# The variance terms of three layer norms move from VectorE to GpSimd

**Trace summary.** One profiled execution on the slowest core, in us unless ns is written; L12 is line 12 of the kernel. 1 busy time (PEld: TensorE's weight loads), 2 busy tenths in 40 slices (PEclk: granted clock), 3 DMA queues, 4 the chain that ended last, 5 costly groups with the idle time before them and its releaser, 6 DMA issues.

```text
span 247.8 us, 4637 instructions
## 1 busy us (share of the span) xinstructions
PE 231.9 (94%) x1549; PEld 131.4 (53%) x1549; DVE 162.5 (66%) x489; ACT 148.7 (60%) x300; POOL 99.2 (40%) x95
## 2 busy tenths in 40 slices
PE   7888699799999999999988999999899999999994
PEld 5566577476777775554433533543433445544442
DVE  2999457974899989999999792758123463113123
ACT  4879867872785857254545907493752745753650
POOL 4000253755662329345865344424227043143231
PEclk9999889756999999999999999999999999999999
DMA  7580000000000000019000932940910025700001
GB/s 191 137 292 24 0 0 3 0 3 0 4 1 0 3 3 0 3 39 220 1 3 13 244 89 62 229 89 4 219 37 0 0 46 123 178 4 16 16 3 32
DMA packets 15239, 14.42 MB, mean 58 GB/s; under 512 B 8528, under 2 KB 13680, under 8 KB 15088
## 3 DMA queue, kind: packets, MB, share of 16 engines
q1 hardware_dynamic: 14240, 13.56, 22.2%
q10 hardware_dynamic: 976, 0.57, 0.8%
HBM read 12.87 MB, written 1.25 MB: 57 GB/s over the span
## 4 chain that ended last, share of the span: by engine, by line
PE 68%; DVE 17%; ACT 7%; issue 6%; POOL 1%; POOLq 0%; DVEq 0%; ACTq 0%
PE ps L1265 21%; PE ps L1278 19%; ACT arena L596 3%; PE ps L1159 3%; PE ps L1136 3%; PE ps L1011 2%; PE ps L1170 2%; PE ps L1120 2%; PE ps L1198 2%; PE ps L1148 2%; DVE scaled L974 2%; DVE y L866 2%; DVE negmax L826 1%; DVE arena L735 1%; PE ps L1093 1%
## 5 line engine op out<-in xcount | busy, mean ns | idle before, releaser
L708 ACT ACTIVATE arena<-ps,cols 128x768 f32<-128x768 f32 (+1 forms) x80 | 73.5, 990 | 30.7 <-PE ps L1265 26.4
L1265 PE MATMUL ps<-xt,w 64*128 64x384 f32 (+1 forms) x320 | 66.2, 544 | 0.2 <-DVE mem L888 0.2
L1278 PE MATMUL ps<-arena,w 128*64 128x384 f32 (+1 forms) x320 | 62.1, 534 | 0.6 <-DVE scaled L974 0.6
L534 POOL TENSOR_TENSOR acc<-acc,scaled 128x384 f32<-128x384 f32 (+1 forms) x34 | 39.3, 1156 | 55.4 <-DVE scaled L974 54.5
L974 DVE SCALAR_TENSOR_TENSOR scaled<-ps,b_col,wide 128x384 f32<-128x384 f32 (+1 forms) x34 | 22.6, 670 | 47.5 <-PE ps L1278 47.5
L495 POOL TENSOR_TENSOR rstd<-vare,minus_half 128x6 f32<-128x6 f32 (+1 forms) x15 | 24.8, 1652 | 47.0 <-DVE vare L770 46.8
L1265 PEld LDWEIGHTS ps<-xt,w 64*128 64x128 f32 x320 | 28.9, 186 | 26.3 <-issue 10.8
L1278 PEld LDWEIGHTS ps<-arena,w 128*64 128x64 f32 x320 | 21.5, 136 | 37.0 <-issue 29.2
L522 POOL TENSOR_TENSOR cum<-cum,turn_n 128x544 f32<-128x544 f32 x8 | 10.9, 1360 | 11.2 <-DVE cum L870 11.2
L596 ACT ACTIVATE arena<-ps,negmax 72x144 f32<-72x144 f32 x32 | 11.7, 375 | 1.8 <-DVE negmax L826 1.6
L735 DVE SCALAR_TENSOR_TENSOR arena<-arena,cols 128x108 f32<-128x108 f32 (+1 forms) x36 | 9.0, 311 | 4.9 <-ACT arena L561 4.8
(11 more groups left out here) (167 smaller groups left out, 375.4 us busy)
## 6 DMA issues: line engine op xcount, KB each, us to landing
wide<-rows_of SPq DMA_DIRECT2D x24, 192.0 KB, 4.4
wide<-rows_of SPq DMA_DIRECT2D x16, 256.0 KB, 5.5
w<-in_w SPq DMA_DIRECT2D x1, 1024.0 KB, 5.3
h0s<-in_txt SPq DMA_DIRECT2D x1, 512.0 KB, 5.3
w<-in_w SPq DMA_DIRECT2D x1, 512.0 KB, 6.1
out<-res SPq DMA_DIRECT2D x4, 128.0 KB, 3.4
out<-res SPq DMA_DIRECT2D x5, 96.0 KB, 2.0
arena<-in_x_a SPq DMA_DIRECT2D x2, 144.0 KB, 3.7
```

What stands on the lines that cost most here:

```text
L534: pool.tensor_tensor(acc[:, g % 2, 0:128 * GW[g]], acc[:, g % 2, 0:128 * GW[g]], scaled[:, i % 2, 0:128 * GW[g]], ALU.add).then_inc(S["acc ...
L708: act.activation(hidden_e[:, i % HIDDEN, 0:2 * n].rearrange("p (h t) -> p h t", h=2), ps[:, b:b + 2, 0:n], ACT.Gelu, bias=col("b1", 2 * e ...
L1265: ins = pe.matmul(ps[:, bank("expert", i) + h, 0:n], w1[r, c:c + 128], xt[r, GC[g]:GC[g] + n], start=True, stop=True)
L1278: ins = pe.matmul(ps[64 * h:64 * h + 64, bank("expert_out", i), 0:n], w2[:, 2 * (i % E) + j, :], hidden_e[:, (2 * i + j) % HIDDEN, n * h:n ...
```

**Timings so far.**

- device time, median of 3 runs: 246.21 us (244.91, 246.21, 246.34)
- span of the profiled execution: 247.8 us
- busy: TensorE, VectorE, ScalarE, GpSimd: 231.9, 162.5, 148.7, 99.2 us
- chain that ended last: TensorE 68%, VectorE 17%, ScalarE 7%, issue 6%, GpSimd 1%
- VectorE, busy tenths in 40 slices: 2999457974899989999999792758123463113123
- GpSimd, busy tenths in 40 slices: 4000253755662329345865344424227043143231

**Reference program.**

```python
def _layernorm(x, axis=-1, eps=1e-05):
    m = jnp.mean(x, axis=axis, keepdims=True)
    v = jnp.var(x, axis=axis, keepdims=True)
    return (x - m) / jnp.sqrt(v + eps)
...
    mu = combined.mean(axis=-1, keepdims=True)
    var = ((combined - mu) ** 2).mean(axis=-1, keepdims=True)
    normed = (combined - mu) / jnp.sqrt(var + 1e-05) * ln_g + ln_b
    return x + normed @ Wo + bo
...
    h = jnp.concatenate([h, txt], axis=1)
    h = h + _L0_attn_ref(_layernorm(h, axis=-1), ...)
    h = h + _L0_ffn_ref(_layernorm(h, axis=-1), ...)
```

**Modification.** GpSimd now reads the six statistics of `bn_stats` itself, and forms the variance in five small operations, each but the first two waiting for the one before, ahead of its root. VectorE keeps `bn_stats` and, for kinds 0 and 2, the sum of the two means. `stat` and `mvar` get a buffer for each kind and group parity, with a wait on the root of two groups earlier. The stage lists are unchanged.

```diff
-        stat = sb("stat", [128, 2, 8, 6])
+        stat = sb("stat", [128, 3, 2, 8, 6])
...
             def root(kind, g):
-                pool.wait_ge(var_ok[kind], g + 1)
-                pool.tensor_tensor(rstd[:, kind, g % 2, 0:nb(g)], vare[:, kind, g % 2, 0:nb(g)],
-                                   minus_half[:, 0:nb(g)], ALU.pow).then_inc(rstd_ok[kind], 1)
+                n = nb(g)
+                st = stat[:, kind, g % 2, 0:n, :]
+                pool.wait_ge(stat_ok[kind], g + 1)
+                mv = mvar[:, kind, g % 2, 0:n]
+                pool.tensor_tensor(mv, st[:, :, 2], st[:, :, 5], ALU.add)
+                link(pool.tensor_tensor(mdif[:, 0:n], st[:, :, 1], st[:, :, 4], ALU.subtract))
+                link(pool.tensor_tensor(mdif[:, 0:n], mdif[:, 0:n], mdif[:, 0:n], ALU.mult))
+                link(pool.tensor_scalar(mdif[:, 0:n], mdif[:, 0:n], 16.0, 64 * EPS, ALU.mult, ALU.add))
+                link(pool.tensor_tensor(mv, mv, mdif[:, 0:n], ALU.add))
+                pool.tensor_tensor(rstd[:, kind, g % 2, 0:n], mv, minus_half[:, 0:n], ALU.pow)\
+                    .then_inc(rstd_ok[kind], 1)
...
             def moments(kind, g, src):
 
                 n = nb(g)
-                st = stat[:, g % 2, 0:n, :]
+                st = stat[:, kind, g % 2, 0:n, :]
+                if g >= 2:
+                    dve.wait_ge(rstd_ok[kind], g - 1)
                 for k in range(n):
-                    ins = dve.bn_stats(stat[:, g % 2, k, :], src[:, 64 * k:64 * k + 64])
-                link(ins)
-                total = msum[:, kind, g % 2, 0:n]
-                dve.tensor_tensor(total, st[:, :, 1], st[:, :, 4], ALU.add)
-                dve.scalar_tensor_tensor(out=mvar[:, 0:n], in0=st[:, :, 2], scalar=64 * EPS, in1=st[:, :, 5],
-                                         op0=ALU.add, op1=ALU.add)
-                link(dve.tensor_tensor(mdif[:, 0:n], st[:, :, 1], st[:, :, 4], ALU.subtract))
-                link(dve.scalar_tensor_tensor(out=msq[:, 0:n], in0=mdif[:, 0:n], scalar=16.0, in1=mdif[:, 0:n],
-                                              op0=ALU.mult, op1=ALU.mult))
-                dve.tensor_tensor(vare[:, kind, g % 2, 0:n], mvar[:, 0:n], msq[:, 0:n], ALU.add)\
-                    .then_inc(var_ok[kind], 1)
+                    ins = dve.bn_stats(st[:, k, :], src[:, 64 * k:64 * k + 64])
+                ins.then_inc(stat_ok[kind], 1)
+                if kind != 1:
+                    dve.wait_ge(stat_ok[kind], g + 1)
+                    link(dve.tensor_tensor(msum[:, kind, g % 2, 0:n], st[:, :, 1], st[:, :, 4], ALU.add))
```

More of the change, by code:

```diff
@@ L290, in fusion_block @@
         xt = sb("xt", [128, COLS])
-        stat = sb("stat", [128, 2, 8, 6])
+        stat = sb("stat", [128, 3, 2, 8, 6])
         msum = sb("msum", [128, 3, 2, 8])
         mdif = sb("mdif", [128, 8])
-        msq = sb("msq", [128, 8])
-        mvar = sb("mvar", [128, 8])
-        vare = sb("vare", [128, 3, 2, 8])
+        mvar = sb("mvar", [128, 3, 2, 8])
         rstd = sb("rstd", [128, 3, 2, 8])
@@ L357, in fusion_block @@
         wide_ld = [sem(f"wide_ld{q}") for q in range(E // 2)]
-        var_ok = [sem(f"var{k}") for k in range(3)]
+        stat_ok = [sem(f"stat{k}") for k in range(3)]
         centred = [sem(f"centred{k}") for k in range(3)]
```

**Effect.** The kernel now needs 1.7% more time.

Against four runs of the kernel before (median 246.28 us), four runs of the change had a median of 250.36 us (248.37 to 251.84): a ratio of the means of 1.0174, 95% interval 1.0107 to 1.0241. In a later set of runs, beside fresh runs of the kernel before (median 246.20 us), the same change took 249.02 us (median): a ratio of the means of 1.0064, interval 0.9985 to 1.0142. The ratios given for the experiments leave out a kernel's slowest runs and mix clock levels, so there too the times at equal clock decide. At equal clock the change costs 2.1 to 2.4 us, 0.8 to 1.0%.

What follows compares the result with a forecast made beforehand. VectorE and TensorE were taken to share the limit where the change acts. Of 2 us gain at most, 1.5 counted, less 0.7 for later roots: 0.8 us gained, 245.4 us predicted, range 243.2 to 248.2 us.

Steps and rivals of the forecast that it cites:

- the loss term of the sum: VectorE's waits for later roots: 0.4 us at 110.31 us, 0.1 at 172.37, 0.2 around 113; 0.7 us in all.
- The gain: VectorE relieved of about 0.5 us per norm, 7.5 us in all; on the path 2 us at most, 1.5 counted.
- The cost of one norm: Five dependent GpSimd operations ahead of each root, 0.2 us each with link: 1.0 to 1.2 us per norm.
- The places: Scaling at 110.31 us (0.4 us), normalisation at 172.37 us (0.1 us), queued roots around 113 us (0.2 us).
- the scaling that had been named with 0.4 us: Scaling at 110.31 us, without slack, directly following the next group's variance: would wait 0.4 us.
- the normalisation behind the queued roots: Queued roots around 113 us: may cost 0.2 us more.
- the last norm, at 171 us: Normalisation at 172.37 us, without slack: would wait 0.1 us.
- the predicted half microsecond: Each root ends about 0.5 us later: GpSimd gains 1.0 to 1.2 us per norm, 0.5 us left VectorE.
- The stretch before 104 us: About two norms before 46 us on the path; with two between 106 and 121 us, 2 us gained at most.
- The way in which it would turn out slower: GpSimd operations cost 0.32 us plus link, roots over 1.2 us later, VectorE stalls: about 249 us; over 1% slower 0.17.

**Why the prediction was wrong.**

The prediction weighed 1.5 us won by relieving VectorE against 0.7 us lost to later roots, and gave 245.4 us, with 243.2 to 248.2 us as its range. The change took 250.36 us (ratio 1.0174, interval 1.0107 to 1.0241); at equal granted clock it costs 2.1 to 2.4 us.

**The step that failed is the loss term of the sum.** With the variance terms left out on both engines the kernel ran at 246.22 us, against 250.36 us for the change at the same granted clock of 0.972 to 0.973: the five small operations on GpSimd cost 4.1 us, 4.3 us at 0.965, where the sum had 0.7. This is the main cause of the outcome. They stand in the dependency from the statistics to the root, on an engine that does them one after another, and VectorE waits at the end: 7.1 us in seven waits for a root, where it had none before.

**The gain was not put too high.** The same kernel without terms is 2.0 to 2.2 us faster than the kernel before at those clocks (3.7 us at 0.999), against 1.5 us predicted. But it is gained only where VectorE doesn't wait for GpSimd. The prediction took the delay of the roots as it would be felt by the old VectorE, 0.7 us, and added to it the gain of a VectorE that arrives earlier, as if the two were independent; beside that gain the loss had to be taken for a VectorE that arrives earlier, and that is the 4.1 us. Around 105 us it is seen in the traces: from the statistics of one norm to those of the third after it VectorE needs 12.15 us with the new buffers but the terms left on VectorE (a kernel that took the same time as the one before), 10.94 us without terms, and 13.33 us with the change. The time freed there became a wait of 2.13 us.

**The cost of one norm was put too low.** The prediction gave GpSimd 1.0 to 1.2 us for the five operations. Undisturbed they took 1.31 us (a start every 0.28 to 0.29 us), beside VectorE's wide operations up to 2.43 us (47.92 to 50.35 us), and 1.69 and 1.81 us in the two norms queued behind the one at 105 us. These are GpSimd's and VectorE's timelines of the change there:

```profile
47.92 0.20 POOL L496 TENSOR_TENSOR mvar<-stat 128x8 f32<-128x8 f32 x1
48.08 0.74 POOL L497 TENSOR_TENSOR mdif<-stat 128x8 f32<-128x8 f32 x1
48.91 0.79 POOL L498 TENSOR_TENSOR mdif<-mdif 128x8 f32<-128x8 f32 x1
...
50.35 1.78 POOL L501 TENSOR_TENSOR rstd<-mvar,minus_half 128x8 f32<-128x8 f32 x1
```

```profile
48.07 0.69 DVE L778 SCALAR_TENSOR_TENSOR xn<-msum,res 128x512 f32<-128x512 f32 x1
...
48.88 0.75 DVE L835 TENSOR_TENSOR arena<-arena,rinv 72x576 f32<-72x576 f32 x1
```

Two operations that need 0.20 us end 0.06 us and 0.07 us after the VectorE operations that started with them. The Trainium skill, page "GPSIMD Engine Reference", section "1. Specifications", has GpSimd's memory interfaces shared with VectorE, in contention with VectorE instructions that take two inputs from the on-chip buffer; both VectorE instructions here do, and the trace agrees (0.74 and 0.79 us against 0.20).

**The places were seen, and each was put too low.** Three norms in a row occupy GpSimd from 104.83 to 114.51 us; with the terms on VectorE, in a trace that enters the stretch 0.57 us earlier, the three roots end at 112.22 us, and GpSimd idles 1.74 us between them. The net delay of VectorE between 103 and 117 us is 1.18 us: 0.54 us up to the scaling that had been named with 0.4 us, 0.41 us at the normalisation behind the queued roots that had 0.2 us, and 0.23 us behind it, with that normalisation taking 1.47 us instead of 0.68. At the last norm, at 171 us, 0.44 us more comes, where 0.1 us had been put. The root of that norm in the kernel before is this:

```profile
170.74 1.57 POOL L495 TENSOR_TENSOR rstd<-vare,minus_half 128x6 f32<-128x6 f32 x1 [8.13 <-DVE vare L770]
```

It ends at 172.31 us, 0.06 us ahead of the normalisation at 172.37 us, so a root later by the predicted half microsecond meant 0.4 us and not 0.1. Together that is 1.6 us in the places named, with 0.7 us for them. With the terms of just four norms put back on VectorE, those of these two places, the stretch again took 12.16 us instead of 13.33 and the kernel 247.2 us instead of 248.6 at the same clock.

**The stretch before 104 us was counted as gain alone.** There GpSimd also does the residual additions and the position stream. From 40 to 72 us it is busy 27.2 of 32 us with the change and 22.3 us with the terms on VectorE. With the first norm alone moved, the kernel took 0.6 to 1.2 us more than before at equal clock. Set beside the trace with the terms on VectorE, the change is 0.26 us ahead at 39 us, 0.44 us behind at 44 us after a wait of 1.09 us for a root, 1.02 us behind at 68 us after one of 1.41 us, and 0.57 us behind at 104 us. No run takes these waits apart.

**The way in which it would turn out slower was named well**, with stalls at 110, 117, 147 and 172 us and 249 us in all (248.6 us was measured at 0.993); it was given too small a chance. Its price was another: an undisturbed operation took 0.28 to 0.29 us with its wait, not 0.32 us and a link. Of those places, that at 147 us counts for little: VectorE waits 0.26 us there, and TensorE is busy all of the 21 us from 137 to 158 us.

**The time before was taken as one number.** The difference between the first medians (250.36 and 246.28 us, by chance 4.1 us too) holds 2.1 to 2.4 us of change; the rest fits the clocks granted to the two sets of four runs (the change's were 0.993, 0.973, 0.973 and 0.966; those of before were not recorded, and their times match the levels 0.993 and 0.999). A repeat of both kernels, in which three of the change's four runs had 0.993, gave a ratio of 1.0064 (0.9985 to 1.0142). Over all runs with a recorded clock, 3 of 8 of the change and 19 of 32 of the kernel before had 0.973 or less, so nothing points to the change as the cause of low clocks; 8 runs are too few to exclude it.

**What to carry to other kernels.**

Count small dependent operations by their starts and not by their size: here GpSimd took 0.20 us for each on 6 columns as on 8, with a start every 0.28 to 0.29 us, and VectorE had a start every 0.08 to 0.20 us. Moving them lengthened the dependency, even though VectorE was the busier engine. Before adding gains and losses of such a move, draw the chain through both engines at each consumer, with the queue of the receiving engine: where the consumer waits for that engine, only that engine's delay counts, and the relief beside it is lost. And compare single runs only at the same granted clock, if the program's executions differ in it by more than the effect.

**What the runs showed of the hardware.**

One program, without any edit, had five levels of mean granted clock from run to run, and its time followed: 244.9 us at 0.999, 246.2 at 0.993, 248.2 at 0.972, 249.7 at 0.966 and 251.2 at 0.959. In the trace at 0.966 the clock fell between 46 and 48 us and stood at 1.2 GHz from 48 to 60 us. From 44 to 48 us TensorE had been busy 0.98 and then 1.31 of 2 us; in the trace at 0.993 with the terms on VectorE it was busy 0.98 and 1.26 us there, and the clock stayed at 2.4 GHz. The Trainium skill, page "TensorE: Matmul & The Clock Gate", Part 1, says that the chip's watch on TensorE's activity runs freely and doesn't start anew with a kernel; no run here shows it.

The root itself became shorter by the change, from a mean of 1898 to 1667 ns for 8 columns and from 1487 to 1333 ns for 6. Before, in the norms with a subtraction of the mean, it began together with VectorE's subtraction (with the terms on VectorE, 2.02 us at 110.20 us beside a subtraction from 110.04 us). Now small operations meet that subtraction and are stretched: the one at 48.08 us took 0.74 us.
